# The softmax maximum subtracted by two 64-row tiles and four full-array matmuls instead of eight full-array matmuls

## The edit

For one pair of heads the old `minus_max` issued eight matmuls: for each head, two key halves and two query halves, each with 128 rows of weights (all of negm for 128 queries, broadcast over 128 columns) and the 128-column identity. The new code treats the 64 queries that lie in a head's own 64 rows and the other 64 queries differently. `minus_max_rows` issues four matmuls of 64 rows, two for each head, head 0 in rows 0 to 63 and head 1 in rows 64 to 127, directly after the scores; `minus_max` then issues two matmuls of 128 rows for each head. Each matmul writes both key halves at once: its moving data is 64 columns of the identity, read twice, so 128 columns, and its output is two stretches of 64 columns, 256 apart. The wait for negm covers both heads ahead of the first of these matmuls. The remaining edits write two waits in another form with the same value.

```diff
+            def score_half(j, tc, half):
+                return S[j][:].rearrange("p (u c h n) -> p u c h n", u=TC, c=TC, h=2)[:, :, tc, half, :]
+
+            def minus_max_rows(a, p):
+                pe.wait_ge(negm_sb.sem, negm_sb.value(a, 2 * p + 2))
+                for tc in range(TC):
+                    for j in range(2):
+                        r = slice(j * R, (j + 1) * R)
+                        mm(score_half(j, tc, j), negm[r, p % 2, j, tc:tc + 1].to_broadcast([R, P]),
+                           ident_bf[r, r].unsqueeze(1).to_broadcast([R, TC, R]),
+                           start=False, stop=False, skip_group_check=True)
+
             def minus_max(a, p, j):
-                wait(pe, negm_sb, a, 2 * p + j + 1)
-                for uc in range(TC):
-                    for tc in range(TC):
-                        c = uc * T + tc * P
-                        ins = mm(S[j][:, c:c + P], negm[:, p % 2, j, tc:tc + 1].to_broadcast([P, P]), ident_bf[:],
-                                 start=False, stop=(uc == TC - 1 and tc == TC - 1), skip_group_check=True)
+                r = slice((1 - j) * R, (2 - j) * R)
+                for tc in range(TC):
+                    ins = mm(score_half(j, tc, 1 - j), negm[:, p % 2, j, tc:tc + 1].to_broadcast([P, P]),
+                             ident_bf[:, r].unsqueeze(1).to_broadcast([P, TC, R]),
+                             start=False, stop=(tc == TC - 1), skip_group_check=True)
                 ins.then_inc(s_ps.sem, 1)
...
                     scores(a, p)
+                    minus_max_rows(a, p)
                     minus_max(a, p, 0)
                     minus_max(a, p, 1)
```

More of the change, by code:

```diff
@@ L748, in mid @@
                 elif pos == 5:
-                    wait(pe, hs_sb, b)
+                    pe.wait_ge(hs_sb.sem, hs_sb.value(b))
                     m0, m1 = mask[:, 0, :], mask[:, 1, :]
@@ L1017, in mid @@
                 elif pos == 3:
-                    wait(act, mask_sb, b)
+                    act.wait_ge(mask_sb.sem, mask_sb.value(b))
                     for c in range(TC):
```

## What the kernel has to compute

```python
xq = jnp.einsum('btd,hrd->bthr', x, Q)
xk = jnp.einsum('bud,hrd->buhr', x, K)
scores = jnp.einsum('bthr,buhr->bthu', xq, xk) / sqrt(dim)
attn = jax.nn.softmax(scores, axis=3)
return jnp.einsum('bthu,bud,hde->bte', attn, x, VO)
```

## The kernel as it stood

| | |
|---|---|
| median of 3 runs | 2300.62 us (2300.42 to 2301.06) |
| profiled execution, its own time | 2299.58 us |
| its span in the profile | 2297.8 us |
| granted TensorE clock, mean | 0.981 |
| TensorE busy | 2116.6 us (92%) |
| TensorE weight loads busy | 1955.4 us (85%) |
| VectorE busy | 1573.3 us (68%) |
| ScalarE busy | 1375.0 us (60%) |
| GpSimd busy | 708.6 us (31%) |
| chain that ended last | TensorE 73%, VectorE 9%, issue 8%, ScalarE 7% |

### Profiler output for the unedited kernel

The page is one execution under the profiler, slowest core; times in us unless marked ns, Lnnn a source line. Parts: engine busy times, 40 slices in busy tenths (PEclk is TensorE's granted clock), DMA queues, the critical chain, the costliest instruction groups (busy, mean ns, idle before and its releaser), DMA issues.

```text
span 2297.8 us, 58148 instructions
## 1 busy us (share of the span) xinstructions
PE 2116.6 (92%) x18891; PEld 1955.4 (85%) x18891; DVE 1573.3 (68%) x5213; ACT 1375.0 (60%) x2926; POOL 708.6 (31%) x989
## 2 busy tenths in 40 slices
PE   7898999989999999999999999999999999999875
PEld 6798988989888888888888888888888888888874
DVE  6576767667767776667777777766766777777651
ACT  4465656565666666666666666666666666666643
POOL 3142524333232232222223233222232232323223
PEclk9899999999999999999999999999999999999976
DMA  3130404123000000000000000000000000000000
GB/s 106 58 113 28 138 11 119 52 71 98 7 7 7 7 5 7 7 7 7 7 7 7 7 7 7 7 2 7 7 7 7 7 7 7 7 7 7 4 4 5
DMA packets 54149, 56.54 MB, mean 25 GB/s; under 512 B 5872, under 2 KB 51664, under 8 KB 54096
## 3 DMA queue, kind: packets, MB, share of 16 engines
q1 hardware_dynamic: 44880, 43.26, 6.4%
q10 hardware_dynamic: 9216, 12.59, 1.9%
HBM read 51.63 MB, written 4.19 MB: 24 GB/s over the span
## 4 chain that ended last, share of the span: by engine, by line
PE 73%; DVE 9%; issue 8%; ACT 7%; POOL 1%; DVEq 1%; DMA 0%; POOLq 0%; ACTq 0%; SPq 0%
PE O L623 15%; PE S L583 6%; PE S L592 5%; PE Y L567 4%; PE F L845 4%; PE M L702 4%; PE F L848 4%; PE Y L531 3%; PE S L531 3%; PE Y L533 2%; PE Y L532 2%; PE S L532 2%; PE S L533 2%; DVE yl L1136 2%; DVE negm L1142 2%
## 5 line engine op out<-in xcount | busy, mean ns | idle before, releaser
L623 PE MATMUL O<-V,Ex 128*128 128x129 f32 x4096 | 502.3, 276 | 0.1
L623 PEld LDWEIGHTS O<-V,Ex 128*128 128x128 f32 x4096 | 480.5, 192 | 0.3 <-issue 0.3
L917 ACT ACTIVATE Ex<-S 128x512 f32<-128x512 f32 x512 | 277.5, 594 | 159.9 <-PE S L592 156.1
L1154 DVE SCALAR_TENSOR_TENSOR acc<-O,rden,acc 128x128 f32<-128x128 f32 x960 | 292.7, 347 | 17.1
L1136 DVE TENSOR_TENSOR yl<-Y,yh 128x512 fp32r<-128x512 f32 x256 | 175.8, 687 | 171.3 <-ACT yh L903 170.9
L903 ACT ACTIVATE yh<-Y 128x512 fp32r<-128x512 f32 x256 | 152.2, 595 | 212.7 <-PE Y L533 200.3
L445 POOL TENSOR_TENSOR a2l<-FF,a2h 128x512 fp32r<-128x512 f32 x128 | 161.9, 1275 | 244.8 <-ACT a2h L1081 240.2
L1142 DVE TENSOR_REDUCE negm<-Y 128x2 bf16<-128x512 f32 x256 | 175.8, 687 | 86.3 <-PE G L567 80.3
L1058 ACT ACTIVATE FF<-F,sh 128x256 f32<-128x256 f32 x248 | 104.0, 471 | 187.4 <-PE F L848 187.1
L567 PE MATMUL Y<-yh 64*128 64x256 f32 x512 | 127.8, 329 | 79.1 <-DVE yl L1136 78.7
L567 PEld LDWEIGHTS Y<-yh 64*128 64x128 f32 x512 | 75.4, 184 | 126.0 <-issue 92.0
(11 more groups left out here) (268 smaller groups left out, 6063.2 us busy)
## 6 DMA issues: line engine op xcount, KB each, us to landing
wgu_in<-in_wgu SPq DMA_DIRECT2D x128, 192.0 KB, 2.3
wd_in<-in_wd ACTq DMA_DIRECT2D x64, 192.0 KB, 2.6
xT_in<-in_xT SPq DMA_DIRECT2D x32, 128.0 KB, 2.0
x_res<-in_x SPq DMA_DIRECT2D x32, 128.0 KB, 2.1
out<-yout SPq DMA_DIRECT2D x32, 128.0 KB, 1.8
stage_in<-in_h SPq DMA_DIRECT2D x8, 256.0 KB, 3.2
FF<-in_qk SPq DMA_DIRECT2D x4, 256.0 KB, 4.8
stage_in<-in_vo SPq DMA_DIRECT2D x4, 256.0 KB, 6.2
```

The lines of the kernel that those rows point to most:

```text
L623: ins = mm(O[j][:, tc * T:tc * T + D + 1], Ex[:, p % 2, j, c:c + P], V[:, uc, h, :], start=(uc == 0), stop=(uc == TC - 1))
L917: act_do(Ex[:, p % 2, j, :], S[j][:], ACT.Exp, scale=SCALE).then_inc(ex_sb.sem, 1)
L1154: ins = v.scalar_tensor_tensor(out=acc[:, tc, :], in0=o[:, tc, 0:D], scalar=rden[:, h % 2, tc:tc + 1], in1=(x_res if h == 0 else acc)[:, t ...
```

## Timing with the edit

Change in run time: -0.53%.

The changed kernel takes 2287.98 us (median of 5 runs, 2286.51 to 2289.45) against 2300.62 us before: 12.6 us less, a ratio of 0.9947 with a 95% interval of 0.9933 to 0.9962. It is faster, by half of what was forecast (24 us). The profiled execution took 2289.26 us.

A forecast was written before the change was run, and what follows sets the result against it. The prediction took TensorE's own queue as the limit: 0.47 us a pair becomes 0.353, saving 0.117 us, 256 times 30 us; less a fifth for waits, 24 us, so 2276.6 us, range 2266 to 2301 us.

The forecast's parts named there:

- 64-row matmuls overlap and the step to the full array is moved, not added: Behind each pair's scores: two couples of 64-row matmuls cost 0.118 us; the 0.09 us step moves behind them, none added.
- The forecast slower side: In the subtraction: 64-row couples do not overlap (0.47 us again), second step adds 0.09 us a pair; 2324 us; slower: chance 0.11.
- 0.117 us saved for a pair: In each pair's subtraction: 0.235 + 0.118 = 0.353 us against 0.47; 256 times, that is 30 us.
- TensorE's own queue is the limit where the change acts: At the subtraction matmuls: TensorE is busy for 92% of the span; one pair's matmuls follow each other without a wait.
- A fifth lost to waits, since most chains start at a matmul that moves earlier: At TensorE's waits for yl and coef: most chains shift along, others' waits grow; a fifth off 30 us leaves 24 us.
- Time on TensorE goes by columns: In the subtraction: 0.059 us for each 128-column full-array matmul, and the same for a couple of 64-row ones.

## Looking back

### Why the forecast had the direction right and twice the size

The change replaces eight full-array subtraction matmuls for each pair of heads with four 64-row ones, which run two at a time, and four full-array ones. It made the kernel 12.6 us faster, 2300.62 to 2287.98 us. The forecast was 24 us: 30 us of TensorE's time saved, less a fifth. The main cause of the smaller gain: behind five of the eight pairs of heads TensorE's array was not what the next matmuls waited for. With the new form behind pairs 1, 4 and 7 alone the kernel took 2289.55 us against 2299.15 us before, 9.6 us less; with the new form behind the other five alone 2297.33 us, 1.8 us less. (The pairs are numbered 0 to 7; behind a pair means from its last scores on; a turn is one pass of the loop, for one of the 32 blocks.)

- **64-row matmuls overlap and the step to the full array is moved, not added: right.** The second couple of 64-row matmuls starts 0.07 us behind the first, and the first full-array one 0.22 us behind the first couple. The step alone took 0.09 us before, so the four cost 0.13 us against 0.118 forecast. The forecast slower side, no overlap or a second step, did not happen.
- **0.117 us saved for a pair: a little too much.** Where nothing else holds TensorE, the distance from the last scores to the next work fell by 0.09 to 0.10 us (0.64 to 0.55 us behind pair 1). Times 256 that is 23 to 26 us and not 30.
- **TensorE's own queue is the limit where the change acts: wrong behind pairs 0 and 2, already before the change.** There the next matmul started 0.055 us after another engine had made its input or freed its output, in every turn of both traces. The forecast took the 0.47 us of eight matmuls from the place behind pair 2; the reading was hardly off, since the two limits lay within 0.01 us of each other, but a saving there could not show.
- **A fifth lost to waits, since most chains start at a matmul that moves earlier: this step failed.** It was sized by the list of waits, in which TensorE waited 78.7 us for the low half of queries and keys (yl) and 29.7 us for the routing weights. About half of the 23 to 26 us was lost, and those two waits grew by only 1.3 us. The losses lie where the list shows nothing, for a wait that is shorter than the modelled tail of the matmul ahead of it leaves no idle time:
  - behind pair 0, nothing kept: the next feed-forward product waits for the low half of the feed-forward net's input (x3l) from GpSimd, and starts 0.05 us after it is ready. Moving that wait behind two products that do not need it gave 0.16 us a turn, 5.2 us in all, in the trace (ratio to before 0.9925 against 0.9947), 0.10 us of it the gain that the change had lost;
  - behind pair 2, nothing kept: ScalarE and VectorE take 1.82 us from one feed-forward product to the next, before and after alike, and the cut lies inside that time. This one is read from the two traces only; no run took the chain away;
  - behind pair 3, 0.03 us of 0.09 kept: there TensorE's instruction stream reads a flag and branches ahead of the next matmul. In the kernel before, eight matmuls cut to half their columns left the next matmul where it was (0.91 us behind the scores), and at all pairs four matmuls of twice the columns brought it to 0.66 us; in the changed kernel four in place of eight behind this pair alone brought it from 0.88 to 0.71 us. The change keeps eight;
  - behind pair 5, 0.03 us kept: the matmuls up to the guard (the approximate scores of the next pair) came 0.09 us earlier, the guard itself 0.03 us or less, since it waits for yl, whose chain is not earlier: ScalarE starts the exponentials 0.67 us behind the scores (0.65 before), because the subtraction of head 0 ends no earlier than it did, and yl is ready 3.96 us behind them (3.94 before). This too is read from traces only;
  - behind pair 6, 0.02 us kept: four feed-forward products came 0.09 us earlier, then the fifth waited for a low half from GpSimd, and all behind it came 0.016 us earlier. Read from traces only as well.
- **Time on TensorE goes by columns: nearly right elsewhere, wrong behind pair 3.** I held to it in an expectation too: that taking both key halves in one full-array matmul, with no 64-row tiles, would leave 2300 us. It took 2285.87 us, 13.3 us less than before and no slower than the change. About half of that, 0.24 us a turn, came from pair 3; behind pairs 1, 5, 6 and 7 the same columns in half the matmuls also gave 0.03 to 0.065 us, and why is open. Four matmuls instead of eight give 0.24 us behind pair 3 in that run, 0.06 us each or more, since with four the array was the limit again, and 0.17 us in the run with pair 3 alone, 0.04 us each. The Trainium skill, "TensorE: Matmul & The Clock Gate", section "Step-by-step: what each phase is for", gives about 62 ns for each matmul that the sequencer decodes in software. The 0.06 us are near that and the 0.04 us are not, and with half their columns the eight matmuls started 0.03 us apart; no run here shows which way this chip decodes.

What stays open: what exactly costs time ahead of the branch behind pair 3. With pair 3 alone as four matmuls and the others as in the change, the next matmul came 0.71 us behind the scores and not 0.66, and why is not known. Nor was it tried to join the change with both edits that gave back its losses; each gave about 5 us.

### What to carry to other kernels

A cut on the busiest engine is worth time only in the stages whose next instruction waits for that engine. Before multiplying a saving by its count, take each place where it acts, find the next instructions, and compare their starts with the ends of all their inputs; an input that ends 0.05 us before the start is the limit, even if the list of waits has no entry. Go on past the first one: behind pairs 5 and 6 the gain was lost a few matmuls or a few microseconds later. Then count instructions too: where the stream has a branch or a register load close behind, fewer and longer matmuls can be worth more than fewer columns. And compare turns of the same kind: three turns of 80 us among 26 of 6.4 us hid a gain of 0.03 us in their mean.

### What the runs showed of the hardware

- Matmuls of 64 rows in bf16 with 128 columns, alternating between rows 0 to 63 and 64 to 127 and between two PSUM banks, overlap: four in 0.13 us, while four full-array ones take 0.24 us (half of 0.47). The step from 64 rows to the full array costs 0.09 us behind fp32r scores (0.21 less 0.12 us) and, worked out from the distances, about as much behind bf16 matmuls (0.22 less 0.13 us).
- Behind a flag read and a branch the next matmul started 0.91 us behind the scores with eight matmuls of 128 or of 64 columns between them, 0.88 us with four of them on 64 rows, and 0.66 or 0.71 us with four of 256 columns.
- An output of two stretches of 64 columns, 256 apart, and moving data read twice cost nothing that shows: behind pair 1 the four full-array matmuls of this form take 1263.74 - 1263.53 = 0.21 us, and the eight of the old form took 1267.17 - 1266.74 = 0.43 us.
